# One head's mask moved behind the attention scores, and the state transposes moved ahead of two heads' transposes

**Profiler page.** How to read it: one execution, slowest core, us unless ns; L and a number is a source line. 1 busy time by engine, 2 the same in 40 slices (tenths; PEclk the granted TensorE clock), 3 DMA queues, 4 the chain that set the end, 5 groups by cost and what they waited for, 6 DMA issues and landing times.

```text
span 479.1 us, 9899 instructions
## 1 busy us (share of the span) xinstructions
PE 453.6 (95%) x3477; PEld 366.2 (76%) x3477; DVE 363.1 (76%) x780; ACT 369.3 (77%) x991; POOL 221.6 (46%) x245
## 2 busy tenths in 40 slices
PE   8999999999999999999999999987999999999972
PEld 7899898867777899999888877865666676667651
DVE  1787788887777777777665568676899999999765
ACT  3688888887676666676765656579999999999995
POOL 1033333446354533333432223211488888887655
PEclk9999999999999999999999999999999999999996
DMA  6332120100000000000000001000011131111003
GB/s 175 112 89 62 45 62 25 44 1 0 1 2 0 1 1 1 0 0 2 0 1 0 0 24 44 1 23 23 25 46 45 47 84 53 46 46 45 25 25 88
DMA packets 30508, 15.73 MB, mean 33 GB/s; under 512 B 1120, under 2 KB 30464, under 8 KB 30464
## 3 DMA queue, kind: packets, MB, share of 16 engines
q1 hardware_dynamic: 30112, 15.01, 11.1%
q10 hardware_dynamic: 352, 0.15, 0.1%
HBM read 10.96 MB, written 4.19 MB: 32 GB/s over the span
## 4 chain that ended last, share of the span: by engine, by line
PE 71%; ACT 18%; DVE 6%; issue 4%; POOL 1%; ACTq 0%; POOLq 0%; DVEq 0%
PE bank L616 17%; PE bank L617 16%; PE bank L618 16%; ACT probs L1105 13%; PE bank L832 3%; PE bank L650 3%; PE bank L627 3%; DVE neg_max L1321 3%; PE bank L637 3%; PE bank L846 2%; PE bank L784 2%; PE bank L762 1%; PE bank L821 1%; ACT gate L1049 1%; ACT gate L1004 1%
## 5 line engine op out<-in xcount | busy, mean ns | idle before, releaser
L1049 ACT ACTIVATE gate<-bank,gate_bias 128x512 f32<-128x512 f32 (+1 forms) x182 | 112.7, 665 | 22.3 <-PE bank L618 21.2
L1105 ACT ACTIVATE probs<-bank,neg_max 128x128 f32<-128x128 f32 x240 | 86.0, 416 | 6.8 <-DVE neg_max L1321 6.8
L508 POOL TENSOR_TENSOR cell<-gate,cell 128x512 f32<-128x512 f32 (+1 forms) x32 | 43.0, 1345 | 80.4 <-ACT gate L1049 80.2
L616 PE MATMUL bank<-state_hi,wih_lo 128*128 128x512 f32 (+1 forms) x182 | 71.6, 393 | 1.5 <-ACT gate L1004 0.9
L618 PE MATMUL bank<-state_hi,wih_hi 128*128 128x512 f32 (+1 forms) x182 | 70.9, 390 | 0.0
L617 PE MATMUL bank<-state_lo,wih_hi 128*128 128x512 f32 (+1 forms) x182 | 70.9, 390 | 0.0
L1055 ACT ACTIVATE cell_tanh<-cell 128x512 f32<-128x512 f32 (+1 forms) x50 | 30.7, 614 | 50.3 <-DVE cell L1302 45.7
L1105 ACT ACTIVATION_READ_ACCUMULATOR probs<-bank,neg_max 128x1 f32 x240 | 61.3, 255 | 0.0
L616 PE MATMUL bank<-hid_hi,whh_lo 128*128 128x512 f32 (+1 forms) x128 | 49.8, 389 | 0.0
L617 PE MATMUL bank<-hid_lo,whh_hi 128*128 128x512 f32 (+1 forms) x128 | 49.0, 383 | 0.0
L618 PE MATMUL bank<-hid_hi,whh_hi 128*128 128x512 f32 (+1 forms) x128 | 48.9, 382 | 0.0
(11 more groups left out here) (147 smaller groups left out, 1067.0 us busy)
## 6 DMA issues: line engine op xcount, KB each, us to landing
xr<-in_x SPq DMA_DIRECT2D x32, 256.0 KB, 2.9
out_dram<-res SPq DMA_DIRECT2D x15, 256.0 KB, 2.4
w_raw<-in_L_gnn_Wih SPq DMA_DIRECT2D x4, 256.0 KB, 3.5
w_raw<-in_L_gnn_Whh SPq DMA_DIRECT2D x3, 256.0 KB, 3.2
out_dram<-res_last SPq DMA_DIRECT2D x2, 128.0 KB, 2.3
wqkv<-in_L_gnn_W SPq DMA_DIRECT2D x1, 192.0 KB, 2.6
wg<-in_L_gnn_Wg ACTq DMA_DIRECT2D x2, 64.0 KB, 2.3
bg_rows<-in_L_gnn_bg SPq DMA_DIRECT2D x2, 64.0 KB, 4.6
```

Source lines behind the costliest of these rows:

```text
L508: pool.tensor_tensor(c, columns(gate[j.turn][GATE_F], j.p), c, ALU.mult).then_inc(kept_done, 1)
L616: pe.matmul(out_bank, lo, x_hi, start=first, stop=False)
L1049: act.activation(columns(gate[j.turn][k], p), columns(bank[:, j.banks + k, :], p), GATE_FUNCTION[k], bias=gate_bias[:, 4 * (p - 1) + k:4 * ...
L1105: e = act.activation(probs[h][:, b, :], bank[:, S_BANK[h], batch(b)], ACT.Exp, bias=neg_max[:, h, b:b + 1], accum_out=den[q][:, b * HEADS ...
```

**Old kernel.**

- median of 3 runs: 481.31 us (481.0 to 481.57)
- the profiled execution: its own time: 480.98 us
- its span: 479.1 us
- TensorE matmul busy: 453.6 us (95%)
- VectorE busy: 363.1 us (76%)
- ScalarE busy: 369.3 us (77%)
- GpSimd busy: 221.6 us (46%)

**Reference program.**

```python
x = layernorm(x + graph_and_lstm(x, adj, ...))
qkv = x @ W                                   # -> q, k, v: batch, head, 128, 32
mask = where(adj == 0, -inf, 0.0)
scores = einsum('bhid,bhjd->bhij', q, k) / sqrt(32) + mask
attn = softmax(scores, axis=-1)
out = einsum('bhij,bhjd->bhid', attn, v)      # -> batch, 128, 128
x = layernorm(x + out)
```

**Change tried.** Twelve of the sixteen masks (heads 0 to 2) wait for the exponentials of head 2 of the group before, no longer for those of head 3. The scores now wait for head 3's exponentials; those of head 3 start their bank's accumulation themselves, and a new function adds head 3's four masks behind all scores. The semaphore of the scores counts two for a group: the first releases the maxima of heads 0 to 2, the second that of head 3. TensorE's transposes of the states come ahead of those of head 2, no longer between those of heads 2 and 3.

```diff
--- before.py
+++ after.py
@@ -813,25 +813,39 @@
                     pe.wait_ge(mask_made, 2)
                     pe.wait_ge(ident_bf_made, 1)
                 else:
-                    pe.wait_ge(exp_done, g * HEADS)
+
+                    pe.wait_ge(exp_done, g * HEADS - 1)
                 for c in range(HEADS):
 
-                    for h in range(HEADS):
+                    for h in range(HEADS - 1):
                         rows = head((h + c) % HEADS)
                         pe.matmul(bank[head(c), S_BANK[h], :].rearrange("i (b j) -> i b j", b=GB), ident_bf[rows, rows],
                                   mask[rows, h:h + 1, :].to_broadcast([HEAD_DIM, GB, P]), start=True, stop=False)
 
+            def last_mask():
+                h = HEADS - 1
+                for c in range(HEADS):
+                    rows = head((h + c) % HEADS)
+                    mm = pe.matmul(bank[head(c), S_BANK[h], :].rearrange("i (b j) -> i b j", b=GB), ident_bf[rows, rows],
+                                   mask[rows, h:h + 1, :].to_broadcast([HEAD_DIM, GB, P]), start=False, stop=True)
+                mm.then_inc(s_mm, 1)
+
             def scores(g, q):
                 if not exists(g):
                     return
                 pe.wait_ge(k_done, g + 1)
                 pe.wait_ge(q_done, g + 1)
+                reach(pe, exp_done, g * HEADS)
                 for b in range(GB):
 
                     for h in range(HEADS):
+
+                        unmasked = h == HEADS - 1
                         mm = pe.matmul(bank[:, S_BANK[h], batch(b)], queries[q][head(h), batch(b)], keys[q][head(h), batch(b)],
-                                       start=False, stop=b == GB - 1)
+                                       start=unmasked and b == 0, stop=not unmasked and b == GB - 1)
+
                 mm.then_inc(s_mm, 1)
+                last_mask()
 
             def turn_probs(g, h):
                 if not exists(g):
@@ -952,8 +966,8 @@
                 turn_x1(g + 2, q)
                 masks(g + 1)
                 scores(g + 1, r)
+                turn_states(g + 4, q)
                 turn_probs(g, 2)
-                turn_states(g + 4, q)
                 turn_probs(g, 3)
 
             attention_schedule(body)
@@ -1317,7 +1331,7 @@
             def maximum(g, h):
                 if not exists(g):
                     return
-                dve.wait_ge(s_mm, g + 1)
+                dve.wait_ge(s_mm, g * 2 + (1 if h < HEADS - 1 else 2))
                 dve.tensor_reduce(neg_max[:, h, :], bank[:, S_BANK[h], :].rearrange("i (b j) -> i b j", b=GB),
                                   AX_X, ALU.max, negate=True).then_inc(max_done, 1)
 
@@ -1370,14 +1384,14 @@
                 if not exists(g):
                     return
                 dve.wait_ge(k_mm, g + 1)
-                reach(dve, s_mm, g - 1)
+                reach(dve, s_mm, (g - 1) * 2)
                 dve.tensor_copy(keys[q][:], bank[:, K_BANK.get(g, TOKEN_BANK), :]).then_inc(k_done, 1)
 
             def copy_q(g, q):
                 if not exists(g):
                     return
                 dve.wait_ge(q_mm, g + 1)
-                reach(dve, s_mm, g - 1)
+                reach(dve, s_mm, (g - 1) * 2)
                 dve.tensor_scalar_mul(queries[q][:], bank[:, TOKEN_BANK, :], HEAD_DIM ** -0.5).then_inc(q_done, 1)
 
             def reciprocal(g, q):
```

**Effect.** The edit saved 0.65% of the run time.

The changed kernel takes 478.19 us (median of 4 runs, 477.9 to 478.47) against 481.31 us: 3.1 us less. The ratio is 0.9935, with a 95% interval of 0.9918 to 0.9953, so the gain lies between 2.3 and 3.9 us. The profiled execution took 477.9 us; its span is 476.1 us.

A forecast was written before the change was run, and what follows sets the result against it. Two attention periods were bounded by 10.6 us from first score through VectorE to the next maximum, plus d, plus 7.87 us over ScalarE. Saving 0.15 us in each of 15 groups, 2.3 us, gave 479.0 us, between 476.0 and 481.2.

The forecast's parts named there:

- The bound before the change: Attention group: ScalarE maximum to mask release 7.87 us, masks 0.37 and first score to maximum 1.24 close a 9.48 us loop.
- That VectorE takes part of the gain back: Attention, VectorE: query copy to reciprocal's end takes 4.31 us, so only 0.15 us a group is gained, not 0.37.
- the 9.11 us that the prediction gave for a change without VectorE's limit: Attention group period with the 0.37 us of masks out of the ScalarE loop: 5.6 us less, 475.8 us in all.
- Turning the states earlier takes away a small VectorE wait, not this chain.: Earlier state transposes on TensorE leave unchanged the path from first score over query copy and VectorE to next maximum, 10.6 us.
- what the prediction allowed (0.1 to 0.3): TensorE queue: d, the us added by four late masks; a quarter of 0.37 is 0.1, draining may make it 0.3.
- the 9.3 to 9.4 us forecast: Attention group period: two periods sum to 10.6 + d + 7.87 us.
- The way to a slower kernel: TensorE: four late masks cost some 0.7 us, period 9.6 us, time about 483 us; chance of slower 0.11.

**Why the prediction was right, and which step was not.**

**What the time went to.** The kernel became 3.1 us faster, from 481.31 to 478.19 us, because one attention group takes 9.24 us instead of 9.48. Group 2 to group 15, 13 periods, took 3.2 us less in the traces. The sixteen masks, 0.37 us together, stood between the fourth head's exponentials and the next scores; twelve now run while TensorE would otherwise wait, and four behind the scores.

**The bound before the change: right.** It was said that a loop over ScalarE (maximum to release of the masks 7.87 us, masks 0.37, first score to maximum 1.24) made the 9.48 us. Transposing the states earlier, with the masks left where they were, changed nothing (481.55 against 481.62 us in the same set of runs): the time that it freed came back as waits for ScalarE (0.59 instead of 0.28 us on TensorE).

**That VectorE takes part of the gain back: right.** The prediction held that 0.37 us a group would not come out whole, because VectorE goes from the query copy to the next maximum without a pause, and that two periods sum to first score to maximum plus maximum to the scores. In the changed kernel that loop closes: 6.30 us from the first score to the query copy, 4.26 on VectorE to the maximum, 7.92 over ScalarE to the scores of the next but one group, 18.48 us in all, 9.24 us a group. With 0.21 us more of VectorE work ahead of the maximum the period grew by 0.12 us, about half as much, as a loop over two groups has it. But VectorE is the limit by a little only: with the maximum brought ahead of other VectorE work the period fell just to 9.21 us. There the loop over ScalarE comes to 1.23 us from first score to maximum and 7.97 from maximum to the next scores, 9.20 us, not to the 9.11 us that the prediction gave for a change without VectorE's limit. That figure let the scores start 7.87 us behind the maximum, as the masks had; 0.10 us came on top. The first score follows the start of the last exponential by 0.71 us (400.03 to 400.74), where the first mask followed by 0.62 us (401.73 to 402.35). Why a score starts 0.09 us later than a mask was not tried.

**The step that failed: "Turning the states earlier takes away a small VectorE wait, not this chain."** It took away two holds of 0.16 us in TensorE's queue, ahead of the key and value products, and they stand in this chain, between the first score and the query copy. The four late masks did cost 0.33 us, a little above what the prediction allowed (0.1 to 0.3), but the path stayed at 6.30 us, since 0.32 us of holds went at the same time. With the masks moved and the states left in their place the holds are back, the period is 9.44 us, now filled by TensorE's own queue with these holds in it, and the time 480.6 us, a gain of 0.24% (0.14 to 0.34%) instead of 0.65%. Neither half brings much alone (0.03 us a group and nothing); together they bring 0.24 us. This is why the loop came to 9.24 us and not to the 9.3 to 9.4 us forecast, and why the gain was 3.1 us and not 2.3. The forecast of 479.0 us was 0.8 us too high, mainly for this reason.

**The way to a slower kernel** that was named, late masks of 0.7 us between row-tiled scores and full transposes, did not come: 0.33 us.

**What the traces differ in besides.** In the changed kernel's trace group 1 to group 2 took 1.0 us longer than before, at a granted clock that fell from 1.00 to about half for some 3 us, the lower of its two levels, 1.2 instead of 2.4 GHz. It is not the change's cost alone: the clock fell in five of the six traces, the one with only the state transposes moved among them (0.50 in the stretch from 326 to 328 us), whose TensorE order up to that point is the old one. Just ahead TensorE had waited 2.2 us for ScalarE, in that trace and in the one whose clock stayed up. And 14 of 18 further runs of the kernel before have a mean granted clock of 0.989 or 0.990; the traces in which the clock fell have 0.986 to 0.990, and the one in which it stayed up has 0.992. The Trainium skill, "TensorE: Matmul & The Clock Gate", section "What's actually happening", says of the rise of the clock when a kernel starts that its moment varies, because the chip's observation does not start with the kernel. The two traces with the same order vary too, 1.00 in one and 0.50 in the other; that this is why was not shown. Between two spans, of which one holds such a stretch, a gain can be misstated by about 1 us.

**What to carry to other kernels.**

Where every engine is nearly full, write down each loop that closes through the queues, also those that need two iterations, and compare their lengths: work taken out of the longest one pays only down to the next (here from 9.48 to 9.24 us, where 0.37 us less in the first loop promised 9.11), and a delay in a loop over two iterations costs about half of itself per iteration (here 0.12 of 0.21 us). A reordering that is worth nothing alone can be what lets another one pay, when it frees the place in a queue that the other fills. Look for such places in the starts of neighbouring instructions, since short holds between matmuls are not marked as waits.

**What the runs showed of the hardware that was not expected.**

The time that the small mask products hold TensorE hardly depends on how many there are: sixteen 0.37 us (402.35 to 402.72), twelve 0.35 us (403.03 to 403.38, where the scores did not wait), and four, between the scores and the full transposes, 0.33 us (392.99 to 393.32). All have 512 columns and lie on different 32 x 32 parts of the array. Split in two they therefore take 0.68 us of TensorE's time instead of 0.37, nearly twice as much. From four to sixteen that is (0.37 − 0.33) / 12 = 0.003 us for each further one. The Trainium skill, "TensorE: Matmul & The Clock Gate", section "Measured speedup vs the span model", says that such a pack takes the time of one product and about 4 ns for each further part; the traces come near its 4 ns, as far as starts rounded to 0.01 us and packs ahead of different products can show it. How much of the four masks' 0.33 us is the passage from products on 32 rows to those on 128 was not separated.
